# A last block of half the edges, and transposed x built in nine blocks with columns used from round 3 on, in a two-layer graph network

## The edit

The last block takes its 512 edges in tiles 4 to 7 alone, so its first four tiles are not gathered, and their one-hot rows are all masked (192 edges in place of 704 are worked twice and masked). The tile indices of the first half are loaded all the same; the matmuls of the block stay as they were. Transposed x is built with three groups to a block (nine blocks) in place of two (thirteen), and layer 0 uses columns from round 3 in place of round 5. The gathers of the last round are written out of the loop. The diff, cut to its core:

```diff
-    SHARED = (BLOCKS * BLOCK - E) // TILES
+    LAST = BLOCK // 2
+    SHARED = ((BLOCKS - 1) * BLOCK + LAST - E) // HALF
...
-    COL_FROM = (5, 1)
+    COL_FROM = (3, 1)
...
-    XT_ROUNDS = -(-XT_GROUPS // (2 * RING))
+    XT_STEP = 3
+    XT_ROUNDS = -(-XT_GROUPS // (XT_STEP * RING))
...
# gathered(): rows that a wait on the gathers of a half block counts to
-            before = layer * ROUNDS * full
+            before = layer * (ROUNDS - (u == RING - 1)) * full
...
# SyncE: indices of the last block, edge features of the last block, loads of x
-                sp.dma_start(tB[BLK_B - 1:BLK_B, :],
-                             a[E - BLOCK:E].rearrange("(b e) -> b e", e=BLOCK)).then_inc(idx_rows_in[2 * n + 1], 16)
+                for h in range(2):
+                    sp.dma_start(tB[BLK_B - 1:BLK_B, :].rearrange("b (p h j) -> b h p j", h=2, j=HALF)[:, h],
+                                 a[E - LAST:E].rearrange("(b p j) -> b p j", p=P, j=HALF)).then_inc(idx_rows_in[2 * n + 1], 16)
...
+                    if isinstance(t, int) and t * RING + u == BLOCKS - 1:
+                        sp.dma_start(ea[:, u, HALF * F:TILES * F], ea_last[layer]).then_inc(ea_in[u], 16)
...
-                        if layer == 0 and isinstance(t, int) and XT_SLOTS <= t * RING + u - 1 < XT_LOADS:
-                            load_x(t * RING + u - 1)
+                        if layer == 0 and isinstance(t, int) and XT_SLOTS <= t * RING + u < XT_LOADS:
+                            load_x(t * RING + u)
...
# GpSimd: gather_block() holds the two waits and the gathers of one block as before
+            def gather(layer, table):
+                with pool.Fori(0, COL_FROM[layer]) as t:
                     for u in range(RING):
+                        gather_block(layer, table, t, u, 0, TILES)
+                with pool.Fori(COL_FROM[layer], ROUNDS - 1) as t:
+                    for u in range(RING):
+                        gather_block(layer, table, t, u, 0, TILES - (u in SHORT))
+                for u in range(RING):
+                    gather_block(layer, table, ROUNDS - 1, u, HALF * (u == RING - 1), TILES - (u in SHORT))
...
# TensorE add_rows0(); VectorE join() has the same condition
-                pe.wait_ge(rows_in[u][h], gathered(0, t, h, u, short))
+                if not (isinstance(t, int) and t * RING + u == BLOCKS - 1 and h == 0):
+                    pe.wait_ge(rows_in[u][h], gathered(0, t, h, u, short))
...
# TensorE turn_x(n); ScalarE keep_x(n) has the same range
-                            for n in range(2 * (t * RING + u), min(2 * (t * RING + u + 1), XT_GROUPS)):
+                            for n in range(XT_STEP * (t * RING + u), min(XT_STEP * (t * RING + u + 1), XT_GROUPS)):
                                 turn_x(n)
...
# VectorE: the mask of the last block
-            nc.vector.memset(rel_v[0:SHARED, BLOCKS - 1, :], -1.0).then_inc(tables_zeroed, 1)
+            nc.vector.memset(rel_v[:, BLOCKS - 1, 0:HALF], -1.0).then_inc(tables_zeroed, 1)
+            nc.vector.memset(rel_v[0:SHARED, BLOCKS - 1, HALF:TILES], -1.0).then_inc(tables_zeroed, 1)
```

More of the change, by code:

```diff
@@ L70, in gnn_two_layers_kernel @@
     META = 12
-    SHARED = (BLOCKS * BLOCK - E) // TILES
+    LAST = BLOCK // 2
+    SHARED = ((BLOCKS - 1) * BLOCK + LAST - E) // HALF
+    assert SHARED * HALF == (BLOCKS - 1) * BLOCK + LAST - E and 0 <= SHARED <= P
     ROW_U = RING // 2
@@ L94, in gnn_two_layers_kernel @@
     XT_GROUPS = -(-XT_TILES // HALF)
-    XT_ROUNDS = -(-XT_GROUPS // (2 * RING))
+    XT_STEP = 3
+    XT_ROUNDS = -(-XT_GROUPS // (XT_STEP * RING))
+    assert XT_GROUPS <= XT_STEP * ((COL_FROM[0] - 1) * RING + COL_U)
     XT_LOAD = TILES
@@ L119, in gnn_two_layers_kernel @@
                edge_attr_17.rearrange("(r j) f -> r (j f)", j=TILES)]
-    EA_LAST = E // TILES - P
+    ea_last = [edge_attr_32.rearrange("(r j) f -> r (j f)", j=HALF)[E // HALF - P:E // HALF, :],
+               edge_attr_17.rearrange("(r j) f -> r (j f)", j=HALF)[E // HALF - P:E // HALF, :]]
     x1 = nc.dram_tensor("x1_rows", (N, D), f32).ap()
@@ L569, in edges, with load_edges @@
                 sp.reg_mov(loaded, 0)
-                def load_edges(start, u, s):
-                    sp.wait_ge(eaT_made, s + 1)
-                    sp.dma_start(ea[:, u, 0:TILES * F], ea_rows[layer][ds(start, P), :]).then_inc(ea_in[u], 16)
+                def load_edges(t, u):
+                    sp.wait_ge(eaT_made, t * RING + (u + layer * BLOCKS + 1))
+                    if isinstance(t, int) and t * RING + u == BLOCKS - 1:
+                        sp.dma_start(ea[:, u, HALF * F:TILES * F], ea_last[layer]).then_inc(ea_in[u], 16)
+                    else:
+                        sp.dma_start(ea[:, u, 0:TILES * F], ea_rows[layer][ds(t * (RING * P) + u * P, P), :]).then_inc(ea_in[u], 16)
                 def stored_so_far():
@@ L595, in one_round @@
                     for u in range(RING):
-                        last = isinstance(t, int) and t == ROUNDS - 1 and u == RING - 1
-                        load_edges(EA_LAST if last else t * (RING * P) + u * P, u, t * RING + (u + layer * BLOCKS))
+                        load_edges(t, u)
                         if not (isinstance(t, int) and t == 0):
@@ L697, in _, with gather_block @@
             nc.gpsimd.memset(eps_c[:, :], EPS).then_inc(consts_set, 1)
-            def gather(layer, table, first, end, columns):
-                with pool.Fori(first, end) as t:
-                    for u in range(RING):
[L702 to L710, removed]
+            def gather_block(layer, table, t, u, first, end):
+                s = t * RING + (u + layer * BLOCKS)
+                pool.wait_ge(idx_ready, s + 1)
+                pool.wait_ge(agg_made, s + 1)
+                pool.sem_inc(pool_waited, 1)
+                for j in range(first, end):
+                    nc.gpsimd.indirect_dma_start(
+                        out=g[:, u, j * D:(j + 1) * D], out_offset=None, in_=table[:, :],
+                        in_offset=bass.IndirectOffsetOnAxis(ap=idx[:, u, j:j + 1].bitcast(u32), axis=0),
+                    ).then_inc(rows_in[u][j // HALF], 16)
+            def gather(layer, table):
+                with pool.Fori(0, COL_FROM[layer]) as t:
+                    for u in range(RING):
+                        gather_block(layer, table, t, u, 0, TILES)
[4 more added lines that the diff above has]
+                    gather_block(layer, table, ROUNDS - 1, u, HALF * (u == RING - 1), TILES - (u in SHORT))
             def normalize(c, u):
@@ L725, in _ @@
             pool.sem_inc(idx_ready, RING)
-            gather(0, x, 0, COL_FROM[0], False)
-            gather(0, x, COL_FROM[0], ROUNDS, True)
+            gather(0, x)
             each_chunk(pool, normalize)
@@ L731, in _ @@
                 pool.wait_ge(stored[n], STORES[n])
-            gather(1, x1, 0, COL_FROM[1], False)
-            gather(1, x1, COL_FROM[1], ROUNDS, True)
+            gather(1, x1)
         @block.tensor
@@ L1305, in _ @@
                 nb = BLK_B if n % 2 else BLK_A
-                dve.wait_ge(idx_rows_in[n], 48 if n % 2 else 16)
+                dve.wait_ge(idx_rows_in[n], 64 if n % 2 else 16)
                 nc.vector.tensor_copy(rowsf[0:nb, n, :], raw[n]).then_inc(rows_cast, 1)
@@ L1382, in _ @@
             nc.vector.tensor_copy(be_rows[0:3, :], be_left[:, 2, :]).then_inc(be_split, 1)
-            dve.wait_ge(tables_zeroed, 3)
+            dve.wait_ge(tables_zeroed, 4)
             dve.wait_ge(meta_set, 3)
@@ L1455, in join @@
                         dve.wait_ge(feat_made, s * 2 + (RING + h + 1))
-                        dve.wait_ge(rows_in[u][h], gathered(1, t, h, u, short))
+                        if not (isinstance(t, int) and t * RING + u == BLOCKS - 1 and h == 0):
+                            dve.wait_ge(rows_in[u][h], gathered(1, t, h, u, short))
                         if short and u == COL_U:
```

## The program it belongs to

```python
# x: (12500, 96) f32; src, dst: 200000 edges, sorted by dst
def layer0(x, src, dst, edge_attr, We, be, W1, b1, W2, b2, gamma, beta):
    msg = relu(x[src] + edge_attr @ We + be)                # edge_attr: (200000, 32)
    h = x + segment_sum(msg, dst)
    h = relu(h @ W1 + b1) @ W2 + b2
    h = (h - mean(h, 0)) * rsqrt(var(h, 0) + 1e-5) * gamma + beta
    return relu(h)

def layer1(x, src, dst, edge_attr, W1, b1, W2, b2, Ws, bs, Wn, bn):
    w = relu(edge_attr @ W1.T + b1) @ W2.T + b2             # edge_attr: (200000, 17)
    agg = segment_sum(w * x[src], dst)
    return relu(x @ Ws.T + bs + agg @ Wn.T + bn)

x = layernorm(x + layer0(x, ...))
return layernorm(x + layer1(x, ...))
```

## Where the time went without the edit

| | before |
|---|---|
| median of three runs | 3679.33 us |
| profiled execution: its own time / its span | 3679.29 us / 3677.4 us |
| busy share of the span: PE, PEld, DVE, ACT, POOL | 75%, 57%, 55%, 56%, 75% |
| gathers (line 707): layer 0 / layer 1 | 1,436 / 1,424 |
| idle time of POOL ahead of the gathers: layer 0 / layer 1 | 438.7 us / 437.0 us |
| chain of waits, share of the span: gathers / issue | 56% / 23% |
| granted TensorE clock, mean | 0.831 |

### Profiler output for the unedited kernel

How to read it: one execution, slowest core, us unless ns; L and a number is a source line. 1 busy time by engine, 2 the same in 40 slices (tenths; PEclk the granted TensorE clock), 3 DMA queues, 4 the chain that set the end, 5 groups by cost and what they waited for, 6 DMA issues and landing times.

```text
span 3677.4 us, 100342 instructions
## 1 busy us (share of the span) xinstructions
PE 2745.1 (75%) x14906; PEld 2113.2 (57%) x14907; DVE 2018.9 (55%) x17557; ACT 2059.9 (56%) x15342; POOL 2746.0 (75%) x2976
## 2 busy tenths in 40 slices
PE   6776666666666666666678888888788878878786
PEld 4444444444444444444467777776677767767675
DVE  3145555554555554555446666666666666666564
ACT  3145555555555555555456666666666666666663
POOL 7777777777777777777577777777777777777776
PEclk9889999898999999998758767868777877787777
DMA  5222222222222222222232222222222222222221
GB/s 130 54 54 54 55 55 54 55 56 55 55 54 55 56 54 55 54 55 55 68 94 55 52 52 52 56 53 52 52 56 52 52 55 53 53 52 56 51 57 43
DMA packets 191267, 209.23 MB, mean 57 GB/s; under 512 B 82188, under 2 KB 145060, under 8 KB 191212
## 3 DMA queue, kind: packets, MB, share of 16 engines
q0 software_dynamic: 91520, 140.76, 18.3%
q1 hardware_dynamic: 99692, 67.85, 6.6%
HBM read 198.67 MB, written 9.60 MB: 57 GB/s over the span
## 4 chain that ended last, share of the span: by engine, by line
POOL 57%; issue 23%; PE 8%; DVE 5%; ACT 2%; DVEq 2%; DMA 1%; SPq 1%; POOLq 1%; ACTq 1%
POOL g L707 56%; DVE xgT L479 3%; PE bank L860 2%; PE bank L847 2%; PE bank L836 1%; ACT xgT L479 1%; DVEq L475 1%; PE bank L810 1%; DMA g<-in_x_dram,idx 1%; DVE g L1468 1%; PE bank L802 1%; ACTq L475 0%; PE bank L893 0%; SPq L430 0%; PE bank L894 0%
## 5 line engine op out<-in xcount | busy, mean ns | idle before, releaser
L707 POOL DMA_INDIRECT g<-in_x_dram,idx x1436 | 1356.8, 945 | 438.7 <-issue 436.2
L707 POOL DMA_INDIRECT g<-x_rows,idx x1424 | 1344.2, 944 | 437.0 <-issue 421.7
L479 DVE COPY xgT<-spare 96x4 uint8 x15072 | 1197.6, 196 | 834.7 <-issue 833.0
L479 ACT COPY xgT<-spare 96x4 uint8 x13840 | 1384.9, 189 | 401.1 <-issue 392.3
L847 PE MATMUL bank<-V_s,hT 97*128 97x96 f32 x3136 | 556.9, 348 | 313.0 <-DVE g L1468 307.1
L860 PE MATMUL bank<-onehot,g 128*96 128x80 f32 (+1 forms) x6272 | 768.9, 291 | 4.8 <-DVE aggA L1447 4.8
L860 PEld LDWEIGHTS bank<-onehot,g 128*96 128x96 f32 x6272 | 749.0, 207 | 5.9 <-issue 5.6
L847 PEld LDWEIGHTS bank<-V_s,hT 97*128 97x128 f32 x3136 | 519.9, 256 | 369.5 <-DVE g L1468 231.1
L810 PE MATMUL bank<-g,ident 128*128 128x384 f32 (+1 forms) x784 | 374.0, 562 | 358.2 <-DMA g<-in_x_dram,idx 354.4
L1132 ACT ACTIVATE g<-bank 128x384 f32<-128x384 f32 x392 | 190.4, 486 | 613.0 <-PE bank L810 607.5
L1203 ACT ACTIVATE hT<-bank,cols 96x512 f32<-96x512 f32 x392 | 259.2, 680 | 375.3 <-PE bank L836 356.6
(11 more groups left out here) (115 smaller groups left out, 1372.8 us busy)
## 6 DMA issues: line engine op xcount, KB each, us to landing
gx<-in_x_dram SPq DMA_DIRECT2D x3344, 0.4 KB
gx<-x_rows SPq DMA_DIRECT2D x3072, 0.4 KB
ea<-in_edge_attr_dram SPq DMA_DIRECT2D x196, 128.0 KB
g<-in_x_dram,idx POOLq DMA_INDIRECT x1436
g<-x_rows,idx POOLq DMA_INDIRECT x1424
ea<-in_edge_attr_dram SPq DMA_DIRECT2D x196, 68.0 KB
shared<-in_x_dram SPq DMA_DIRECT2D x25, 187.5 KB
shared<-in_x_dram SPq DMA_DIRECT2D x12, 384.0 KB, 4.0
```

The source lines that it names most:

```text
L479: last = self.copy(xgT_bytes[:, to:to + 4], xT_bytes[:, ds(col, 4)])
L707: nc.gpsimd.indirect_dma_start(out=g[:, u, j * D:(j + 1) * D], out_offset=None, in_=table[:, :], in_offset=bass.IndirectOffsetOnAxis(ap=id ...
```

## Expected

The prediction took GpSimd's gathers, one every 1.25 us, to set the pace where the change acts. Its terms summed as 3679.3 - 7.5 - 0 - 4.3 = 3667.5 us, range 3662 to 3671.5.

## Measured

Change in run time: +0.55%.

| | before | changed |
|---|---|---|
| median | 3679.33 us (3678.65 to 3680.07) | 3698.89 us (3698.51 to 3701.97) |
| ratio of the changed kernel to the one before | | 1.0055, 95% interval 1.0041 to 1.0070 |
| profiled execution: its own time / its span | 3679.29 us / 3677.4 us | 3700.55 us / 3698.7 us |
| last gather of layer 0 starts | 1799.9 us | 1787.5 us |
| first gather of layer 1 starts | 1880.6 us | 1871.8 us |

The kernel became slower by 19.6 us. Layer 0 gave what was expected: its gathers end 12.4 us earlier, and layer 1 starts 8.8 us earlier. Layer 1 lost it. From its first gather to the end of the span it took 1796.8 us before (3677.4 - 1880.6) and 1826.9 us after (3698.7 - 1871.8), though it has four gathers fewer.

What follows compares the result with a forecast made beforehand.

Steps and rivals of the forecast that it cites:

- GpSimd sets the pace, a gather every 1.25 us: Where the change acts: GpSimd's indirect gathers, one every 1.25 us, with issue gaps are about 80% of the chain.
- The sum 3679.3 - 7.5 - 0 - 4.3: Whole kernel: the time before less the savings of the removed gathers gives 3667.5 us.
- Six gathers in rounds 3 and 4 give 7.5 us: Layer 0, three blocks: last-tile gathers become column copies mid-stream, so all six count, 6 x 1.25 = 7.5 us.
- Four gathers less in the last block of layer 0 give nothing: End of layer 0: the last block's gathers hide behind the second-to-last block's late rows, so 0 us.
- Four gathers less in the last block of layer 1 give 4.3 us: End of layer 1: last gather issued 5.0 us earlier, last aggregation starts near 3657 instead of 3661.31, 4.3 us.
- A third group of transposes costs 1.0 us a block and no wait: Start of layer 0: the group waits for ScalarE's copy, about 1.0 us per block; no GpSimd wait expected.
- The strongest way to end slower, late x loads, 3685 us: Late x loads or copies hold gathers 2 us in each of nine blocks, 18 us, outweighing 11.8; slower: chance 0.04.

Runs made afterwards that it cites:

- the half block alone: Changed kernel with columns from round 5 and transposed x in thirteen blocks as before, keeping only the last block's halved gathers: 3673.32 us, ratio 0.9984 to the kernel before.

## Looking back

### Why the prediction was wrong

The main cause is the place of VectorE's code. The changed kernel has the same loop for layer 1 on VectorE, but for one instruction, and it lies 179 instructions nearer to the start of the program, and there its code is fetched again in every round: 263 code packets in place of 35, a turn of the loop of 3.83 us in place of 1.04, and 37.16 us a round in place of 36.16. Moved on by 50 idle instructions, the same changed kernel took 3665.38 us, 33.5 us less. The kernel before, with its code put at the changed kernel's place by 77 idle instructions and nothing of the change, took 3706.35 us, 27.4 us more than the unmoved one timed beside it (3678.96 us).

Point by point:

- *GpSimd sets the pace, a gather every 1.25 us.* This held in layer 0 and for the first rounds of layer 1. It is the step that failed in the rest of layer 1: the prediction put nothing for VectorE, and summed only what gathers and the last blocks give. VectorE had only about 2 us a round to spare, by an estimate: with 80 idle instructions put ahead of VectorE's code, the kernel before went at VectorE's own 36.60 us a round with 2.6 us more idle time at the loop's head, so without it VectorE would need some 34.0 of the 36.2 us. In the changed kernel it needed 37.16 us against 36.2 us for 29 gathers, the ring of four blocks took up the difference for some 18 rounds, and then the gathers dropped from 161 to 155 in 200 us. The sum 3679.3 - 7.5 - 0 - 4.3 lacked a term of +33.5 us for this. How large the term is hangs on the ring too: at 36.60 us a round the same kernel before took 3681.97 us, since the backlog filled the ring only near the end of the layer.
- *Six gathers in rounds 3 and 4 give 7.5 us.* Right. In the changed kernel with 50 idle instructions ahead of VectorE's code layer 1 starts at 1872.7 us in place of 1880.6, 7.9 us earlier.
- *Four gathers less in the last block of layer 0 give nothing.* Right. With the half block alone (columns and transposes as before, 3673.32 us) layer 1 starts at 1880.5 us in place of 1880.6. The last gather of layer 0 started 4.4 us earlier there (1795.4 us in place of 1799.9), and that was hidden. In the changed kernel the second-to-last block's rows land late as forecast, 5.4 us after the last of its gathers.
- *Four gathers less in the last block of layer 1 give 4.3 us.* Right in the way, too small in size. With the half block alone layer 1 took 1790.1 us from its first gather to the end, 6.7 us less than the 1796.8 before. The last aggregation starts 3.8 us earlier, counted from the layer's first gather (3657.44 - 1880.5 against 3661.31 - 1880.6). The other 2.9 us, which the prediction put at nothing, come behind it: TensorE was idle for 0.5 us ahead of that aggregation in place of 4.8, its granted clock was 0.88 from there on (3657 to 3664 us) in place of 0.50 (3661 to 3671 us), and the first two products took 1.07 and 1.00 us in place of 1.98 and 1.88.
- *A third group of transposes costs 1.0 us a block and no wait.* Right. The first aggregations came 6.38 us apart in place of 5.38, and GpSimd waited for TensorE no more than before (0.9 us in all, 1.5 before).
- *The strongest way to end slower, late x loads, 3685 us.* It did not happen; the kernel ended slower for another reason, and that reason was in none of the prediction's sentences.

So the change itself does what was forecast, and somewhat more: with the loop at a good place it gains 14.2 us (3665.38 us against 3679.61 us of the kernel before timed beside it), where 11.8 were forecast. The time that was measured is that gain less the 33.5 us.

The Trainium skill, Runtime: NRT & Kernel Launch, section Instruction fetch mechanics, says that code comes in blocks into a small instruction memory, and that a "taken branch whose target isn't in the current 2-page window forces a DMA fetch of the target page before execution can continue". The traces agree on the wait at the loop's turn (3.83 us in place of 1.04) and on code packets in every round; where the page gives blocks of 16 KiB, the packets here are 8,192 bytes, about five to a round (214 in the 1,590 us of the stretch, at 37.16 us a round).

Why the loop stays in place at a start of 83 to 85 and not at 33 or 36 is open. 331 instructions touch three pieces of 128 or four, by where they begin; but counted from the start of the compiled program it is the loop at 33 that touches three (33 + 331 = 364) and the loop at 84 that touches four (415), so the number of pieces explains the fetching only if the borders of the loaded program lie elsewhere. Five packets a round (41 KB) are also more than the loop's own 21 KB (331 instructions of 64 bytes). Where the borders lie, and how much code VectorE holds, was not measured.

### What to carry to other kernels

A change that adds or takes away static code ahead of a loop moves that loop in its engine's program, and a loop of some 20 KB can then start to fetch its code in every turn (shown here for VectorE alone); compare the code packets of the two profiles, and the idle time marked "issue" at the head of the loop, before any other cause is looked for. If they differ, move the code by some idle instructions at the engine's start and time again, since otherwise a good change is thrown away for the place of its code. Packets alone do not say what is lost: with 265 of them and VectorE in 34% of the chain, the kernel before took 3681.97 us, 2.4 us more than with 35. And an engine that isn't in the chain can still have little room: take its own time for a round, not its busy share (VectorE was 55% busy and, by the estimate above, had 2 us in 36 to spare).

### What the runs showed of the hardware that was not expected

- A loop of VectorE of 331 instructions moved five packets of 8.2 KB of code in each round at one place (214 packets in 1,590 us), and none at another (one packet). With the loop at the costlier of two such places the changed kernel lost 33.5 us, and the kernel before 27.4 us.
- Three instructions decided most of the price. With the same number of packets (263), the changed kernel took 3698.89 us with the loop at 33 of 128 and 3674.04 us at 36.
- 128 idle semaphore increments at the start of VectorE put off its first cast from 5.85 to 13.05 us, and layer 0's last gather by 3.0 us; 80 put off the cast to 8.60 us and the last gather by 0.1 us (1800.0 against 1799.9).
